# Conditioned residual chain on one core: the step loop written out, tables read in place, and two weight modulations moved from GpSimd to ScalarE

**Profiler page.** The page is one execution under the profiler, slowest core; times in us unless marked ns, Lnnn a source line. Parts: engine busy times, 40 slices in busy tenths (PEclk is TensorE's granted clock), DMA queues, the critical chain, the costliest instruction groups (busy, mean ns, idle before and its releaser), DMA issues.

```text
span 366.4 us, 9655 instructions
## 1 busy us (share of the span) xinstructions
PE 292.9 (80%) x3981; PEld 227.8 (62%) x3981; DVE 254.9 (70%) x388; ACT 196.1 (54%) x278; POOL 136.2 (37%) x134
## 2 busy tenths in 40 slices
PE   4859675476979999989793987999989697869665
PEld 3616564263856886778473865887678466656444
DVE  0234587894999698979885599889988974782130
ACT  2404166514565687569651756496649645772021
POOL 8020313338824262436142453246415441423030
PEclk9989855559999889999895999898999986798899
DMA  5988967977853679478937594379848946001401
GB/s 165 378 202 183 229 138 190 250 126 160 189 151 116 116 206 224 135 171 197 227 94 163 147 226 134 50 193 236 206 68 217 214 128 141 18 2 24 128 6 59
DMA packets 61984, 56.84 MB, mean 155 GB/s; under 512 B 26760, under 2 KB 47160, under 8 KB 61814
## 3 DMA queue, kind: packets, MB, share of 16 engines
q1 hardware_dynamic: 61686, 55.99, 64.0%
q0 software_dynamic: 256, 0.22, 0.2%
HBM read 17.79 MB, written 8.92 MB: 73 GB/s over the span
## 4 chain that ended last, share of the span: by engine, by line
PE 29%; DVE 27%; issue 15%; SPq 13%; DMA 8%; POOL 4%; ACT 3%; DVEq 0%; POOLq 0%; ACTq 0%
PE psum L1075 8%; DMA o_t<-o_rows 6%; SPq L301 6%; PE psum L1029 5%; SPq L406 4%; PE psum L1085 3%; DVE o_rows L784 3%; DVE x L792 3%; DVE row_sum L762 3%; SPq L373 3%; DVE x_res L724 3%; DVE y L799 2%; DVE row_max L752 2%; DMA gram<-part_l 2%; DVE cur_a L712 2%
## 5 line engine op out<-in xcount | busy, mean ns | idle before, releaser
L605 ACT ACTIVATE diag<-z_t 32x512 f32<-32x512 f32 x128 | 96.9, 757 | 29.1 <-DVE z_t L772 26.4
L480 POOL TENSOR_TENSOR z<-z,row_inv 128x512 f32<-128x512 f32 x32 | 34.0, 1066 | 100.2 <-DVE row_inv L765 100.2
L1029 PE MATMUL psum<-gram 98*32 98x32 bf16 x2048 | 59.5, 305 | 9.2 <-DMA gram<-part_l 3.5
L1029 PEld LDWEIGHTS psum<-gram 98*32 98x32 bf16 x2048 | 57.1, 216 | 14.6 <-issue 10.8
L493 POOL TENSOR_TENSOR w_mod<-w_t,cur_c 128x1024 f32<-128x1024 f32 x16 | 31.9, 2013 | 46.9 <-DVE cur_c L823 46.9
L594 ACT ACTIVATE z<-z 128x512 f32<-128x512 f32 x32 | 24.6, 770 | 45.3 <-DVE z L755 45.2
L1045 PE MATMUL psum<-diag,keys_v 128*16 128x128 f32 x1024 | 37.3, 296 | 14.1 <-ACT diag L605 14.1
L1045 PEld LDWEIGHTS psum<-diag,keys_v 128*16 128x16 f32 x1024 | 28.1, 113 | 25.2 <-ACT diag L605 12.0
L1007 PE MATMUL psum<-x_t,w_mod 128*128 128x256 f32 x128 | 38.4, 465 | 5.9 <-issue 5.7
L792 DVE SCALAR_TENSOR_TENSOR x<-psum,cur_c,x_res 128x256 f32<-128x256 f32 x32 | 29.7, 1023 | 18.4 <-PE psum L1075 18.0
L1075 PE MATMUL psum<-o_t,w_mod 128*128 128x256 f32 x128 | 32.4, 410 | 8.1 <-DMA o_t<-o_rows 6.9
(11 more groups left out here) (118 smaller groups left out, 398.1 us busy)
## 6 DMA issues: line engine op xcount, KB each, us to landing
gram<-part_h SPq DMA_DIRECT2D x48, 256.0 KB, 5.4
gram<-part_m SPq DMA_DIRECT2D x32, 256.0 KB, 6.7
x_in<-in_x_dram SPq DMA_DIRECT2D x8, 512.0 KB, 9.1
gram<-part_l SPq DMA_DIRECT2D x16, 256.0 KB, 3.7
keys_dram<-keys SPq DMA_DIRECT2D x32, 128.0 KB, 6.1
keys_v<-keys_dram SPq DMA_DIRECT2D x8, 512.0 KB, 4.3
o_t<-o_rows SPq DMA_DIRECT2D x32, 128.0 KB, 4.1
out_dram<-out_sb SPq DMA_DIRECT2D x8, 512.0 KB, 8.8
```

The lines of the kernel that those rows point to most:

```text
L480: pool.tensor_tensor(z[:, b], z[:, b], row_inv[:, b, :].unsqueeze(2).to_broadcast([P, GC, 32]), ALU.mult).then_inc(norm_done, 1)
L605: act.activation(diag[r, b, :, r], z_t[r, b], ACT.Copy).then_inc(diag_done, 1)
L1029: last = mm(psum[32 * q:32 * q + 32, SC + n % 2, 32 * g:32 * g + 32], left[:, :, q * G + grp], right[:, :, q * G + grp], start=True, stop= ...
```

**Old kernel.**

- median of 3 runs: 370.45 us (368.34 to 372.09)
- the profiled execution: time, span: 368.25 us, 366.4 us
- busy, share of the span: PE 80%, DVE 70%, PEld 62%, ACT 54%, POOL 37%
- mean granted TensorE clock: 0.874 of full speed
- chain that ended last: PE 29%, DVE 27%, issue 15%, SPq 13%, DMA 8%, POOL 4%, ACT 3%

**Reference program.**

```python
def modulated_linear(x, s, aff_w, aff_b, w, b):
    style = s @ aff_w.T + aff_b
    w_mod = w[None, :, :] * style[:, None, :]
    demod = jax.lax.rsqrt(jnp.sum(w_mod * w_mod, axis=2) + EPS)
    w_mod = w_mod * demod[:, :, None]
    return jnp.einsum('bni,boi->bno', x, w_mod) + b
# layer 0: 16 heads of 16, q = k = v = modulated_linear(x, ...)      ("first projection")
#          A = softmax(q k^T / 4); out = modulated_linear(A v, ...)  ("second projection")
# layer 1: y = clip((x * styles) @ weight.T * dcoefs + bias, -256, 256)
# layer 2: up(relu(x @ w_down)), both weights gated by the condition, plus its input
# layer 3: x @ (U V) + bias, U decoded from the condition, rank 30
x = x + layer0(x); x = x + layer1(x); x = x + layer2(x); x = x + layer3(x)
```

**Modification.** The loop is replaced by its four steps written out, so that every step's number is known when the program is built. The copies into `cur_a`, `cur_c` and `um_pad` go: `table_a`, `table_c` and a `um_pad` for all 16 samples are read in place (`um_pad` is cleared at 3072 elements per partition instead of 384 and 480). `modulate`, two GpSimd instructions for each step, becomes `modulate_o` and `modulate_l1`, four ScalarE instructions each; they stand in the body that uses the weights, around the evacuation of the next keys.

```diff
@@ steps (all engines)
-            with eng.Fori(0, (STEPS - 4) // 2) as m:
-                body(Step(2 * m + 2, 0, m + 1), "XKPSBC")
-                body(Step(2 * m + 3, 1, m + 1), "XKPSBC")
+            for i in range(2, STEPS - 2):
+                body(Step(i, i % 2, i // 2), "XKPSBC")
@@ GpSimd
-            def modulate(n, c, col, done):
-                styles = cur_c[:, c.par, col:col + 4].rearrange("p (k b) -> p b k", b=NB)
-                pool.tensor_tensor(w_mod[n][:, :, :, :], w_t[:, n].unsqueeze(1).to_broadcast([P, NB, KC, F]),
-                                   styles.unsqueeze(3).to_broadcast([P, NB, KC, F]), ALU.mult).then_inc(done, 1)
...
-                if "B" in stages:
-                    pool.wait_ge(cur_c_set, s.i + 1)
-                    wait(pool, c1_mm, 2 * s.i)
-                    modulate(1, s, 0, wo_done)
-                    wait(pool, c2_mm, 2 * s.i)
-                    modulate(2, s, 8, w1_done)
@@ ScalarE
+            def modulate_o(c):
+                if c.i == 0:
+                    act.wait_ge(su_tab, 7)
+                wait(act, c1_mm, 2 * c.i)
+                for b in range(NB):
+                    for k in range(KC):
+                        act.activation(w_mod[1][:, b, k, :], w_t[:, 1, k, :], ACT.Copy,
+                                       scale=table_c[:, c.i, 2 * k + b:2 * k + b + 1]).then_inc(wo_done, 1)
+            def modulate_l1(c):
+                wait(act, c2_mm, 2 * c.i)
+                for b in range(NB):
+                    for k in range(KC):
+                        act.activation(w_mod[2][:, b, k, :], w_t[:, 2, k, :], ACT.Copy,
+                                       scale=table_c[:, c.i, 8 + 2 * k + b:8 + 2 * k + b + 1]).then_inc(w1_done, 1)
...
                 if "B" in stages:
                     exponent(s, 1)
+                if "C" in stages and not (s.i == STEPS):
+                    modulate_o(c)
                 if "K" in stages:
                     keys_evacuate(following(s))
+                if "C" in stages:
+                    modulate_l1(c)
                 if "B" in stages:
                     spread_diagonal(s, 0)
                     spread_diagonal(s, 1)
...
+                if ends:
+                    modulate_o(s)
@@ VectorE
             def prepare_a(a):
-                wait(dve, keys_ev, 4 * a.i)
-                dve.tensor_copy(cur_a[:, :], table_a[:, a.i, :]).then_inc(cur_a_set, 1)
-                dve.wait_ge(cur_a_set, a.i + 1)
                 wait(dve, k_mm, 2 * a.i)
...
-            def take_matrices(s):
-                wait(dve, c5_mm, s.i)
-                dve.tensor_copy(cur_c[:, s.par, 16:17], table_c[:, s.i, 16:17]).then_inc(u_done, 1)
-                dve.tensor_copy(um_pad[:, :, :, 0:RANK], um_all[:, bass.ds(NB * s.i, NB), :, :]).then_inc(u_done, 1)
...
-            def take_columns(s):
-                wait(dve, y3_done, s.i - 1)
-                dve.tensor_copy(cur_c[:, s.par, 0:16], table_c[:, s.i, 0:16]).then_inc(cur_c_set, 1)
@@ TensorE
             def project_o(c):
                 pe.wait_ge(ld_o, 64 * (c.i + 1))
-                pe.wait_ge(wo_done, c.i + 1)
+                pe.wait_ge(wo_done, 4 * (c.i + 1))
```

More of the change, by code:

```diff
@@ L52, in wait @@
 def wait(eng, sem, count):
-    if isinstance(count, int) and count <= 0:
+    if count <= 0:
         return
     eng.wait_ge(sem, count)
-def held(eng, *values):
-    return [v if isinstance(v, int) else eng.snap(v) for v in values]
 def cond_resid_kernel(nc, x, cond, ka_w, ka_b, k_w, k_b, oa_w, oa_b, o_w, o_b, w1, b1, la_w, la_b,
@@ L106, in cond_resid_kernel @@
         table_c = sb("table_c", [P, STEPS, 17])
-        cur_a = sb("cur_a", [P, 8])
-        cur_c = sb("cur_c", [P, 2, 17])
         w_t = sb("w_t", [P, LAYERS, KC, F])
@@ L112, in cond_resid_kernel @@
         v_rows = sb("v_rows", [P, F])
-        um_all = sb("um_all", [P, B, KC + 1, RANK])
+        um_pad = sb("um_pad", [P, B, KC + 1, HID])
         gcols = sb("gcols", [P, 5 * HID])
@@ L163, in cond_resid_kernel @@
                     .rearrange("p (b k r) -> p b k r", b=B, k=KC) for m in (x1, x2)]
+        um_all = um_pad[:, :, :, 0:RANK]
         u_all = um_all[:, :, 0:KC, :]
@@ L177, in rest_banks @@
         def rest_banks(c):
-            return pa if isinstance(c.i, int) and c.i == STEPS - 1 else pc
+            return pa if c.i == STEPS - 1 else pc
         ld_k = sem("ld_k")
@@ L333, in load_gates @@
             def load_gates(s):
-                used, first = held(sp, 2 * s.i, NB * s.i)
-                rows = rows_dram[bass.ds(first, NB), :]
+                used, first = 2 * s.i, NB * s.i
+                rows = rows_dram[first:first + NB, :]
                 wait(sp, gate_mul, used)
@@ L350, in spread @@
             def spread(a):
-                evacuated, read, split, stored = held(sp, 4 * (a.i + 1), CH * (a.i - 1), a.i + 1, 64 * (a.uses + 1))
+                evacuated, read, split, stored = 4 * (a.i + 1), CH * (a.i - 1), a.i + 1, 64 * (a.uses + 1)
                 sp.wait_ge(keys_ev, evacuated)
@@ L358, in store_keys @@
                         .then_inc(st_keys[a.par], 16)
-                start = isinstance(a.i, int) and a.i == 0
+                start = a.i == 0
                 if not start:
@@ L364, in spread @@
                 wait(sp, g_mm, read)
-                if isinstance(a.i, int) and a.i == 1:
+                if a.i == 1:
                     sp.wait_ge(su_u, UCH)
@@ L389, in load_x @@
             def load_x(a):
-                first, used = held(sp, a.i * T, 2 * (a.i - 1))
-                rows = x_rows[bass.ds(first, T), :].rearrange("(q p) f -> p q f", p=P)
+                first, used = a.i * T, 2 * (a.i - 1)
+                rows = x_rows[first:first + T, :].rearrange("(q p) f -> p q f", p=P)
                 wait(sp, xt_mm, used)
@@ L399, in body @@
                     spread(following(s))
-                if isinstance(s.i, int) and s.i == 0:
+                if s.i == 0:
                     decoder_in()
@@ L410, in body @@
                     c = preceding(s)
-                    first, ready = held(sp, c.i * T, 2 * (c.i + 1))
-                    rows = out_rows[bass.ds(first, T), :].rearrange("(q p) f -> p q f", p=P)
+                    first, ready = c.i * T, 2 * (c.i + 1)
+                    rows = out_rows[first:first + T, :].rearrange("(q p) f -> p q f", p=P)
                     sp.wait_ge(out_ev, ready)
@@ L465, in _ @@
             with nc.allow_non_contiguous_dma(reason="bias columns"):
-                pool.wait_ge(pads_done, 7)
+                pool.wait_ge(pads_done, 6)
                 for b in range(NB):
@@ L574, in keys_evacuate @@
             def keys_evacuate(a):
-                if isinstance(a.i, int) and a.i == 0:
+                if a.i == 0:
                     act.wait_ge(ld_bias_k, 16 * 2)
@@ L582, in keys_evacuate @@
                     act.wait_ge(h_done, a.i)
-                act.wait_ge(cur_a_set, a.i + 1)
+                if a.i == 0:
+                    act.wait_ge(su_tab, 2)
                 for c in range(KC):
@@ L588, in keys_evacuate @@
                         act.activation(keys[:, c, t], pa[:, c, t], ACT.Identity, bias=biases[:, 3, c:c + 1],
-                                       scale=cur_a[:, 4 + 2 * c + b:5 + 2 * c + b]).then_inc(keys_ev, 1)
+                                       scale=table_a[:, a.i, 4 + 2 * c + b:5 + 2 * c + b]).then_inc(keys_ev, 1)
             def exponent(s, n):
@@ L599, in spread_diagonal @@
                 wait(act, av_mm, CH * s.i + n - 1)
-                if isinstance(s.i, int) and s.i == 0 and n == 0:
+                if s.i == 0 and n == 0:
                     act.wait_ge(diag_zero, 1)
@@ L613, in evacuate_l1 @@
                     act.activation(y[:, o, t], rest_banks(c)[:, o, t], ACT.Identity, bias=bias1[:, o:o + 1],
-                                   scale=cur_c[:, c.par, k:k + 1]).then_inc(c2_ev, 1)
+                                   scale=table_c[:, c.i, k:k + 1]).then_inc(c2_ev, 1)
             def body(s, stages):
                 c = preceding(s)
-                ends = isinstance(s.i, int) and s.i == STEPS - 1
+                ends = s.i == STEPS - 1
                 if "B" in stages:
                     exponent(s, 1)
+                if "C" in stages and not (s.i == STEPS):
+                    modulate_o(c)
                 if "K" in stages:
                     keys_evacuate(following(s))
+                if "C" in stages:
+                    modulate_l1(c)
                 if "B" in stages:
@@ L649, in body @@
                     wait(act, c6_mm, 2 * c.i)
-                    act.activation(y3[:, :], rest_banks(c)[:, 0, 0:N], ACT.Identity, bias=cur_c[:, c.par, 16:17])\
+                    act.activation(y3[:, :], rest_banks(c)[:, 0, 0:N], ACT.Identity, bias=table_c[:, c.i, 16:17])\
                         .then_inc(y3_done, 1)
@@ L717, in prepare_a @@
                         dve.tensor_scalar(w_mod[0][:, b, c, :], w_t[:, 0, c, :],
```

(34 more changed lines are left out.)

12 lines of the change are left out of this document (2 added, 10 removed).

**Outcome.** The edit cost 1.3% of the run time.

The changed kernel takes 375.24 us (median of 4 runs, 374.94 to 376.57), the kernel before beside it 369.51 us. The ratio is 1.0134, with a 95% interval of 1.0084 to 1.0184: slower by 1.3%. The profiled execution has a span of 373.2 us against 366.4 us. Executions of one and the same kernel differ by a few per cent in time, with the clock that TensorE is granted, so ratios and their intervals are taken here from the faster executions of both kernels, while medians are over all of them.

What follows compares the result with a forecast made beforehand. The prediction took a steady step as a ring of VectorE, a DMA and TensorE, about 35 us each. It summed 370.45 - 7.5 + 8.5 + 1.0 = 372.5 us, range 360 to 382 (faster 0.31, same 0.32, slower 0.37).

Steps and rivals of the forecast that it cites:

- the 9.5 set: Predicted loss from modulating on ScalarE: 8.5 us over steps 2 to 6 and 1.0 us in step 7.
- The turn of the loop: Between steps 3 and 4: 5.74 us of issue and a slower key projection (5.68 against 3.72 us) go; 7.5 us gained once.
- VectorE's copies and waits on GpSimd go: The transfer before the second projection starts at least 1.9 us earlier; worth at most 1.4 us in steps 2 to 6, 7 us.
- The first group delays the second projection and the keys: Behind the exponent, 1.9 us for four instructions: 0.7 us lost at the second projection, about 1.4 us at VectorE's adds.
- 1.7 us lost in each of five steps (2 to 6), and 1 us in step 7: Net loss per step from modulating on ScalarE: 8.5 us over five steps, 1 us in step 7; setup and tail have slack.
- a ScalarE that may run late up to the next exponents: Behind the second group, which delays the diagonal copies further; named without a size of its own.
- The second group may stay on the path as well: Strongest way to end slower by over 1%: layer 1's modulations cost 1.9 us more in five steps, 382 us.
- The modulations might fit into idle time, for 358 us: Alternative on ScalarE: modulations fit its idle time, so the 7.5 us and some 5 of the 7 us remain gained.

**Why the prediction was right.**

The change joins a gain of about 7 to 10 us and a larger loss. The main cause of the loss that the runs isolate is one thing: the four ScalarE instructions that scale the weights of the second projection (the first group; the four for layer 1 are the second) stand between the exponent and the evacuation of the next keys, where the next step waits for both. Moved ahead of that exponent, into 2.31 us in which ScalarE idles, the same instructions brought the kernel from 1.0134 (1.0084 to 1.0184) of the time before to 0.9964 (0.9904 to 1.0025), some 6 us, of 13.7 that the profile shows lost. With all modulations on ScalarE left out after the first step the ratio was 0.9871 (0.9769 to 0.9973), and with both groups on GpSimd again, beside the written-out steps, the kernel took 363.2 us beside 372.9 us for the kernel before.

The forecast was 372.5 us, with 360 to 382 us and slower the likeliest side; 375.24 us were measured, beside 369.51 us. The direction and the instructions that cost the time were right. That the time was met within 1% is in part luck: the loss was put at places where little of it lies, and about half of what a step lost came with TensorE's clock, for which the sum had no term: 4.2 us more were lost than the 9.5 set, and the range had room for it. Point by point:

- **The turn of the loop is worth 7.5 us, once: held.** In the profile the interval over the turn was 42.2 us and the ordinary one 35.3, so 6.9 us; in the changed kernel no step shows that idle. With the loop kept and the modulations moved, TensorE still stood idle for 4.62 us there. On the cause, the Trainium skill, "Runtime: NRT & Kernel Launch", section "Instruction fetch mechanics", says that fetching is sequential and that a taken branch out of the loaded pages stalls until its target is fetched. The trace agrees as far as it goes: the idle is named "issue", that is without a releaser, and it stands at the turn alone.
- **VectorE's copies and waits on GpSimd go, but little of that reaches the end: held.** The pair that adds the bias to x took 0.85 us with GpSimd idle, after the change, and 2.53 us beside its modulation, before, and the 1.86 us copy went altogether. VectorE was busy 24.6 us less, and its wait for the next scores grew from 12.8 to 34.5 us. The Trainium skill, "SBUF — State Buffer", section "SBUF: two separate sides", says that VectorE and GpSimd share a port pair that one of them holds for a whole instruction. The trace agrees: a copy of 8 columns lasted 1.86 us while GpSimd worked, and 0.16 us in the setup, where it did not.
- **The first group delays the second projection and the keys: held; what that costs was put at the wrong places.** Four instructions took 1.69 us (1.9 had been assumed); the weights were ready 0.1 us before the second projection started, and the time from the end of the exponent to VectorE's split of the keys, which waits for their evacuation, grew from 1.86 to 3.44 us. The prediction charged 0.7 us to the second projection and about 1.4 us to VectorE's adds behind it. But from the start of the key projection to that of the second projection the step grew by 0.3 us only, and from there to layer 1, where the adds lie, by nothing (7.3 us before and after).
- **1.7 us lost in each of five steps (2 to 6), and 1 us in step 7: too small.** The profile shows 2.7 us on average in each of four intervals (38.0 instead of 35.3 us), 0.9 us gained ahead of them, 3.4 us lost in the interval with step 7 and 0.4 us behind it: 13.7 us where 9.5 were set. In the seventh step no key projection hides the modulations, so the second projection waits for the first group itself (TensorE idles 1.85 us there), and ScalarE's copies for the attention values follow both groups. Of the 2.7 us, 0.95 lie between layer 1 and layer 2; the prediction had named this without a price, as a ScalarE that may run late up to the next exponents. Another 1.4 us lie behind the start of layer 2, where TensorE works without a pause and the same matmuls took 9.75 us at a granted clock of 1.00 and 11.4 to 12.4 us at 0.85 to 0.78. This had no term. The key projections were at the lower clock too (4.8 to 6.1 us, where 3.72 us was assumed; before, two of five took 3.72 us, at 1.00), but little of that counts, as TensorE had waited behind a fast one for the transfer of the attention output. Nor can it be charged to the modulations alone: without them the key projection took 3.72 us in two steps and 4.7 to 5.4 in three, and with GpSimd modulating beside the written-out steps 4.9 to 5.4 us.
- **The second group may stay on the path as well (the price of 382 us): it did not.** Moved into idle time by itself, it left the ratio at 1.0121 (1.0021 to 1.0221), which is the change's own.
- **The modulations might fit into idle time, for 358 us: not in the places they were given.** Moved there, the ratios were 0.9964 and 0.9952; 358 us would have been 0.966. So even then less than that forecast came back. Part of the reason is in the forecast's sum: it took one step's wait for the transfer of the attention output, 1.39 us, five times, for 7 us, while the five waits before were 0.38, 1.39, 0, 0.58 and 1.54 us, together 3.9 us.

The sum by the profile: -6.9 + 10.8 - 0.9 + 3.4 + 0.4 = +6.8 us, the difference of the two spans (373.2 - 366.4).

What stays open: whether the 32 second-group instructions and the hidden first group cost something small (0.9871 without any, 0.9952 with both hidden, with overlapping intervals), what sets the clock of layers 2 and 3 and of the key projection, and by which way the place of the first group changes it. The mean granted clock was 0.842 to 0.847 in the four executions of the change as made, and 0.853 to 0.866 in those with the first group ahead of the exponent that the ratio uses.

**What to carry to other kernels.**

Work moved to an engine with 46% idle time is only free in the places where that engine idles: read in the timeline which instruction stands behind the new one, and what waits for it. Here an engine's queue runs in order, so the same four instructions in each step cost 6 us less ahead of an exponent than behind it. And before crediting time freed on an engine, look for what the next wait of that engine is: of VectorE's 24.6 us, 21.7 went into a longer wait for TensorE. Last, split a step at the starts of one engine's groups before and after: a delay seen at one place, here 1.6 us at the keys, need not be what the step loses.

**What the runs showed of the hardware that was not expected.**

- The turn of the hardware loop had been foreseen, and its price is now measured: 6.9 us of an interval of 42.2, with TensorE idle for 5.7 us of it; the steps written out ran through without such an idle.
- One and the same run of matmuls, layers 2 and 3 with the last attention values, took 9.75 us at a granted clock of 1.00 and 11.4 to 12.4 us at 0.85 to 0.78, with TensorE at work without a pause in both; the changed kernel met the lower clock there in three of four ordinary intervals, the kernel before in none of three.
- In a stretch of about 3 us behind the first gram transfers of a step, ScalarE, VectorE and GpSimd all stretch at once. In the changed kernel:

```profile
167.72 5.09 POOL L474 TENSOR_TENSOR rest<-keys,part_h 128x1024 f32<-128x1024 f32 x1 [2.08 <-DVE part_h L729]
...
168.40 8.27 ACT L581 ACTIVATE diag<-z_t 32x512 f32<-32x512 f32 x8
...
169.41 3.15 DVE L788 SCALAR_TENSOR_TENSOR x<-psum,table_c,x_res 128x256 f32<-128x256 f32 x2
```

Undisturbed, these took 2.13, 5.1 (eight of 0.64) and 0.87 us. The stretch is there before the change too, where the GpSimd subtraction mostly ended ahead of it (2.1 to 2.2 us in seven of eight steps; after, 4.6 to 5.1 us in five of eight). GpSimd isn't what holds the other two: before the change, two instructions of VectorE took 3.38 us from 165.88 on and one diagonal copy of ScalarE 3.48 us from 165.68 on, with no instruction on GpSimd from 165.87 to 168.25. The DMA engines are at a busy share of about 1.0 in it. It was not isolated, and it is no explanation of the loss, since the kernel without modulations, at 0.9871, shows the subtraction at 4.1 to 5.1 us as well.
